# Product with V in column tiles of 32, softmax sums in a bank of their own

### What is the reference?

```
x: [16, 2048, 1024] f32      16 heads of 64
q, k, v = x @ Wq, x @ Wk, x @ Wv
attn    = softmax(q k^T / 65536)             per head, 2048 x 2048
x1      = layernorm(x + concat(attn v) @ WO)
xr, xk  = mix of x1 and x1 one token earlier, by mu_r, mu_k
out     = layernorm(x1 + sigmoid(xr @ Wr) * (relu(xk @ Wk)^2 @ Wv))
```

### What does the change do?

V lies in VTB without ones (128 columns per head pair). A block's product is eight matmuls of 32 output columns (one column tile each, four tiles across the array) into one bank, and eight more with 32 columns of ones into a bank DS, where tile c sums over 256 queries (head c // 2, half c % 2). ScalarE reads DS directly, and VectorE multiplies in eight 32x256 pieces, in two steps of four. The weight ring has 10 slots in place of 6; the planner's figures follow.

```diff
-NR = 6
-VW = 192
+NR = 10
+VW = 128
@@ plan
-        now["pe"] = max(now["pe"], at["exp", u, b]) + 0.98
+        now["pe"] = max(now["pe"], at["exp", u, b]) + 0.85
...
-            quota = 8.0 if heavy else 7.0 if chain and chain[0][0] == "WO" else 4.0
+            quota = 8.0 if heavy else 7.0 if chain and chain[0][0] == "WO" else 5.0 if u in (4, NU - 1) else 4.0
@@ tensor, "P"
-                        for half, pv in ((0, PVA), (1, PVB)):
-                            if j == 0 and heads:
-                                pe.wait_ge(pvb_ev if half else pva_ev, heads)
-                            for e in range(2):
-                                kt = 2 * j + e
-                                c = (kt * NHP + hp) * VW + 64 * half
-                                last = mm(pv[:, :], VTB[:, c:c + 128],
-                                          PB[:, pb + 1024 * e + 512 * half:pb + 1024 * e + 512 * half + 512],
-                                          kt == 0, kt == NKT - 1)
+                        if j == 0 and heads:
+                            pe.wait_ge(pv_ev, heads)
+                        for e in range(2):
+                            kt = 2 * j + e
+                            for c in range(4):
+                                v = (kt * NHP + hp) * VW + 32 * c
+                                w = pb + 1024 * e + 512 * (c // 2)
+                                mm(PV[32 * c:32 * c + 32, :], VTB[:, v:v + 32], PB[:, w:w + 512],
+                                   kt == 0, kt == NKT - 1, tp=(0, 32 * c))
+                        if j == 0 and heads:
+                            pe.wait_ge(ds_ev, heads)
+                        for e in range(2):
+                            kt = 2 * j + e
+                            for c in range(4):
+                                w = pb + 1024 * e + 256 * c
+                                last = mm(DS[32 * c:32 * c + 32, 0:256], ONE[:, :], PB[:, w:w + 256],
+                                          kt == 0, kt == NKT - 1, tp=(0, 32 * c))
@@ scalar, "N"
-                        act.activation(DN[0:64, :], TA[i][64:128, :], AF.Ln)
-                        act.wait_ge(pvb_ev, n[tok])
-                        act.activation(DN[64:128, :], TB[i][0:64, :], AF.Ln).then_inc(a_step, 1)
...
-                        act.activation(DN[:, :], DN[:, :], AF.Exp, scale=-1.0).then_inc(rec_done, 1)
+                        act.wait_ge(P_mm, n["P", tok[1], tok[2] * JB + JB - 1])
...
+                        act.activation(LD[:, :], DS[:, 0:256], AF.Ln).then_inc(ds_ev, 1)
...
+                        act.activation(RC[n[tok] % 2][:, :], LD[:, :], AF.Exp, scale=-1.0).then_inc(rec_done, 1)
@@ vector
-                own(dve.memset(bass.AP(VTB, 64, [[NKT * NHP * VW, 128], [VW, NKT * NHP], [1, 64]]), 1.0))
+                own(dve.memset(ONE[:, :], 1.0))
...
-                        dve.tensor_copy(TA[i][:, :], PVA[:, :]).then_inc(pva_ev, 1)
-                        dve.tensor_copy(TB[i][:, :], PVB[:, :]).then_inc(pvb_ev, 1)
+                        dve.tensor_copy(TA[i][:, :], PV[:, :]).then_inc(pv_ev, 1)
...
-                        dve.tensor_tensor(ABA[0:64, hp * QT:(hp + 1) * QT], TA[i][0:64, :], DN[0:64, :], ALU.mult)
-                        dve.tensor_tensor(ABA[64:128, hp * QT:(hp + 1) * QT], TB[i][64:128, :], DN[64:128, :],
-                                          ALU.mult).then_inc(norm_done, 1)
+                        for c in (2 * half, 2 * half + 1):
+                            w = 256 * (c % 2)
+                            for p in (64 * half, 64 * half + 32):
+                                inst = dve.tensor_tensor(ABA[p:p + 32, hp * QT + w:hp * QT + w + 256],
+                                                         TA[g % 2][p:p + 32, w:w + 256],
+                                                         RC[g % 2][32 * c:32 * c + 32, :], ALU.mult)
+                        inst.then_inc(norm_done, 1)
```

More of the change, by code:

```diff
@@ L148, in ready @@
         elif kind == "WO":
-            need = [("NM", grp[1], NHP - 1), ("XF", grp[1], grp[2] // 2)]
+            need = [("NM", grp[1], NHP - 1, 1), ("XF", grp[1], grp[2] // 2)]
         elif kind == "ST":
@@ L289, in product @@
         if j == JB - 1:
[L290 to L293, removed]
+            two = (u, hp - 2) if hp > 1 else (u - 1, hp + 6)
+            if two[0] >= 0:
+                until(("NM",) + two + (0,))
+                until(("NM",) + two + (1,))
             order.append(("N", u, hp))
-            at["pv"] = dve(now["pe"], 1.4)
-            at["rec", u, hp] = act(at["pv"], 1.85)
+            at["pv"] = dve(now["pe"], 0.7)
+            at["rec", u, hp] = act(now["pe"], 0.95)
             need = [("rec", u, hp)]
@@ L299, in product @@
                 need.append(("WO", u - 1, 7, 1 if u - 1 in SPLIT else FULL))
-            later.append((("NM", u, hp), need, 1.4))
+            for half in (0, 1):
+                later.append((("NM", u, hp, half), need + [("NM", u, hp, 0)] * half, 1.6))
     order += [("init",)] + [("WARM", i) for i in range(24)]
@@ L478, in build_nc @@
         TA = [sbt("ta0", [128, QT], F32), sbt("ta1", [128, QT], F32)]
-        TB = [sbt("tb0", [128, QT], F32), sbt("tb1", [128, QT], F32)]
-        DN = sbt("dn", [128, QT], F32)
+        LD = sbt("ld", [128, 256], F32)
+        RC = [sbt("rc0", [128, 256], F32), sbt("rc1", [128, 256], F32)]
         SF = sbt("sf", [128, QT], F32)
@@ L486, in build_nc @@
         ONES = sbt("ones", [128, 128], BF16)
+        ONE = sbt("one", [128, 32], BF16)
         MUS = sbt("musb", [128, 18], F32)
         SQ = [pst("psa", [128, 1024]), pst("psb", [128, 1024])]
-        PVA = pst("pspva", [128, 512])
-        PVB = pst("pspvb", [128, 512])
+        PV = pst("pspv", [128, 512])
+        DS = pst("psds", [128, 512])
         BANK = [pst("psg0", [128, 512]), pst("psg1", [128, 512])]
@@ L506, in build_nc @@
         exp_done, R_ev, R_done = sem("exp_done"), sem("R_ev"), sem("R_done")
-        rec_done, rstd_done, a_step = sem("rec_done"), sem("rstd_done"), sem("a_step")
+        ds_ev, rec_done, rstd_done, a_step = sem("ds_ev"), sem("rec_done"), sem("rstd_done"), sem("a_step")
         sq_done, scaled_done = sem("sq_done"), sem("scaled_done")
@@ L513, in build_nc @@
         mean_ev, var_ev = sem("mean_ev"), sem("var_ev")
-        pva_ev, pvb_ev, norm_done = sem("pva_ev"), sem("pvb_ev"), sem("norm_done")
+        pv_ev, norm_done = sem("pv_ev"), sem("norm_done")
         ysq_done, y2sq_done, apply_done = sem("ysq_done"), sem("y2sq_done"), sem("apply_done")
@@ L612, in _ @@
                                 elif kind == "WO" and oc == 0:
-                                    pe.wait_ge(norm_done, n["NM", u, NHP - 1])
+                                    pe.wait_ge(norm_done, n["NM", u, NHP - 1, 1])
                                 elif kind in ("R", "FK") and oc == 0:
@@ L688, in _ @@
                     elif kind == "N":
-                        i = n[tok] % 2
+                        act.wait_ge(P_mm, n["P", tok[1], tok[2] * JB + JB - 1])
                         if n[tok] > 1:
-                            act.wait_ge(norm_done, n[tok] - 1)
-                        act.wait_ge(pva_ev, n[tok])
-                        act.activation(DN[0:64, :], TA[i][64:128, :], AF.Ln)
-                        act.wait_ge(pvb_ev, n[tok])
-                        act.activation(DN[64:128, :], TB[i][0:64, :], AF.Ln).then_inc(a_step, 1)
-                        step += 1
-                        act.wait_ge(a_step, step)
-                        act.activation(DN[:, :], DN[:, :], AF.Exp, scale=-1.0).then_inc(rec_done, 1)
+                            act.wait_ge(rec_done, n[tok] - 1)
+                        act.activation(LD[:, :], DS[:, 0:256], AF.Ln).then_inc(ds_ev, 1)
+                        if n[tok] > 2:
+                            act.wait_ge(norm_done, 2 * (n[tok] - 2))
+                        act.wait_ge(ds_ev, n[tok])
+                        act.activation(RC[n[tok] % 2][:, :], LD[:, :], AF.Exp, scale=-1.0).then_inc(rec_done, 1)
                     elif kind == "LN":
@@ L794, in _ @@
                         src = BANK[place[tok]]
-                        dve.tensor_copy(
-                            bass.AP(VTB, c, [[NKT * NHP * VW, 128], [VW, 2], [128, 2], [1, 64]]),
-                            src[:, 0:256].rearrange("p (a b c) -> p a b c", a=2, b=2)).then_inc(V_ev, 1)
+                        dve.tensor_copy(VTB[:, c:c + 256], src[:, 0:256]).then_inc(V_ev, 1)
                     elif kind == "Q":
@@ L807, in _ @@
                         dve.wait_ge(P_mm, n["P", u, hp * JB + JB - 1])
-                        dve.tensor_copy(TA[i][:, :], PVA[:, :]).then_inc(pva_ev, 1)
-                        dve.tensor_copy(TB[i][:, :], PVB[:, :]).then_inc(pvb_ev, 1)
+                        if n[tok] > 2:
+                            dve.wait_ge(norm_done, 2 * (n[tok] - 2))
+                        dve.tensor_copy(TA[i][:, :], PV[:, :]).then_inc(pv_ev, 1)
                     elif kind == "NM":
```

(32 more changed lines are left out.)

### Where does the old version spend its time?

One profiled execution on the slowest core, in us unless ns is written; L12 is line 12 of the kernel. 1 busy time (PEld: TensorE's weight loads), 2 busy tenths in 40 slices (PEclk: granted clock), 3 DMA queues, 4 the chain that ended last, 5 costly groups with the idle time before them and its releaser, 6 DMA issues.

```text
span 1847.2 us, 32025 instructions; the slowest of 8 cores (1837.3 to 1847.2 us)
## 1 busy us (share of the span) xinstructions
PE 1684.7 (91%) x9418; PEld 775.5 (42%) x9583; DVE 1024.7 (55%) x1891; ACT 1282.4 (69%) x1543; POOL 86.2 (5%) x136
## 2 busy tenths in 40 slices
PE   6999998999999998999998999989998998898875
PEld 3444444443444332344343444543354434332554
DVE  3233336835594548464475553693669356845565
ACT  1465676788788867766656447778877887888543
POOL 2000000010000010001000000000100000000001
PEclk8999999999999999999999999999999999998998
DMA  9621235483423290223112214323442334231544
GB/s 159 143 58 14 62 72 140 115 166 120 132 75 98 75 210 20 79 61 112 52 47 80 69 36 136 99 88 90 114 121 81 95 107 125 63 89 57 162 135 149
DMA packets 92787, 180.36 MB, mean 98 GB/s; under 512 B 9680, under 2 KB 17872, under 8 KB 92624
## 3 DMA queue, kind: packets, MB, share of 16 engines
q1 hardware_dynamic: 66960, 121.67, 22.0%
q0 software_dynamic: 25664, 56.63, 14.8%
HBM read 169.88 MB, written 31.46 MB: 109 GB/s over the span
## 4 chain that ended last, share of the span: by engine, by line
PE 67%; DVE 11%; ACT 9%; issue 9%; DMA 3%; DVEq 0%; POOL 0%; ACTq 0%; SPq 0%; POOLq 0%
PE psg L556 36%; PE pspva L556 11%; PE pspvb L556 9%; PE psa L556 7%; PE psb L556 5%; ACT pb L686 4%; DMA xtb<-xT 2%; DVE sb L873 1%; DMA wsc<-wr 1%; DVE sa L855 1%; ACT sg L716 1%; ACT sg L714 1%; DVE sf L905 1%; DVE xka L883 1%; DVE ta L808 1%
## 5 line engine op out<-in xcount | busy, mean ns | idle before, releaser
L686 ACT ACTIVATE pb<-psa 128x1024 bf16<-128x1024 f32 x512 | 522.3, 1020 | 391.9 <-PE psa L556 385.4
L686 ACT ACTIVATE pb<-psb 128x1024 bf16<-128x1024 f32 x512 | 521.1, 1018 | 0.0
L556 PE MATMUL psg<-xtb,wr 128*128 128x512 bf16 (+1 forms) x1446 | 346.4, 374 | 17.3 <-DVE sf L919 6.4
L556 PE MATMUL pspva<-pb,vtb 128*128 128x512 bf16 x941 | 295.2, 389 | 25.5 <-DVE ta L808 12.3
L556 PE MATMUL pspvb<-pb,vtb 128*128 128x512 bf16 x998 | 303.9, 384 | 1.2 <-issue 0.2
L556 PE MATMUL psa<-qtb,ktb 64*128 64x512 bf16 x1024 | 201.4, 390 | 26.1 <-ACT pb L686 24.5
L556 PEld LDWEIGHTS psg<-xtb,wr 128*128 128x128 bf16 x1472 | 144.1, 99 | 182.2 <-issue 28.7
L556 PE MATMUL psb<-qtb,ktb 64*128 64x512 bf16 x1024 | 197.8, 381 | 21.4 <-ACT pb L686 18.9
L556 PE MATMUL psg<-xra,wr 128*128 128x512 bf16 (+1 forms) x688 | 155.1, 361 | 15.9 <-ACT sg L714 13.8
L556 PEld LDWEIGHTS pspvb<-pb,vtb 128*128 128x128 bf16 x1024 | 100.3, 99 | 126.9 <-issue 11.2
L556 PE MATMUL psg<-xka,wr 128*128 128x256 bf16 (+1 forms) x890 | 131.3, 293 | 9.2 <-DVE xka L886 2.7
(11 more groups left out here) (56 smaller groups left out, 1526.4 us busy)
## 6 DMA issues: line engine op xcount, KB each, us to landing
wr<-wsc SPq DMA_DIRECT2D x408, 256.0 KB, 2.7
y<-xT POOLq DMA_DIRECT2D x32, 512.0 KB, 6.7
wr<-wts POOLq DMA_DIRECT2D x56, 256.0 KB, 5.2
wsc<-wr SPq DMA_DIRECT2D x56, 256.0 KB, 3.9
outT<-y POOLq DMA_DIRECT2D x28, 512.0 KB, 5.2
xtb<-xT POOLq DMA_DIRECT2D x8, 1024.0 KB, 29.7
outT<-y POOLq DMA_DIRECT2D x8, 256.0 KB, 3.4
musb<-mus SPq DMA_DIRECT2D x1, 9.0 KB, 1.8
```

The lines of the kernel that those rows point to most:

```text
L556: return pe.matmul(out, lhsT, rhs, start=start, stop=stop, tile_position=tp, skip_group_check=True)
L686: act.activation(PB[:, pb + 1024 * e:pb + 1024 * (e + 1)], SQ[e][:, :], AF.Exp, scale=SCALE).then_inc(exp_done, 1)
```

### What were the times without the change?

| | |
|---|---|
| time, median of 3 | 1847.81 us |
| profiled execution, its time / span | 1848.75 / 1847.2 us |
| TensorE busy | 1684.7 us (91%) |
| weight loads | 775.5 us (42%) |
| VectorE busy | 1024.7 us (55%) |
| ScalarE busy | 1282.4 us (69%) |
| chain that ended last | PE 67%, DVE 11%, ACT 9%, issue 9%, DMA 3% |
| mean granted TensorE clock of the slowest core | 0.979 |

### What happened to the run time?

Faster: a run takes 2.4% less time than it did.

The changed kernel takes 0.9761 of the time before, 95% interval 0.9731 to 0.9791: faster, by about 44 us of 1848. The executions that the ratio counts took 1803.90 and 1805.12 us, against 1846 to 1848 before. (The median over all four, 1851.61 us, includes two in which the cores of one die ran at a lower granted clock, which the ratios leave out; those of the experiments still count some in which a few cores had 0.96 to 0.97, so the difference between the fastest executions stands beside them.)

A forecast was written before the change was run, and what follows sets the result against it. TensorE was taken to set the pace in attention, ScalarE where no projection fills in. About 59 us saved on the path, a few more from ring and constants, a few back for VectorE: 1790 us, 8 in 10 between 1745 and 1850.

The forecast's parts named there:

- the shorter product with V on TensorE: Each block's product with V on TensorE falls from 0.88 to some 0.77 us, 56 us over 512 blocks.
- the three quarters that the forecast had put on the path: Share of TensorE's 56 us saved in the products with V that was counted as shortening the kernel's path.
- The feared case: Sixteen small products per block go at weight-load pace, 1.55 us, giving about 2190 us; slower by over 2% had 0.18.
- the shorter reciprocal: ScalarE swaps three 0.63 us passes per head pair for two of half the columns: 67 us less, a quarter on the path.
- take a few back: VectorE's longer multiply, some 80 us more work mostly hidden at 55% busy, costs a few us on the path.
- The weight ring of ten slots: Ten weight slots, together with the shorter constants at the start, give a few us more.
- the shorter constants at the start: Shorter constants at the kernel's start, together with ten weight slots, give a few us more.
- the two main terms: Path savings of three quarters of TensorE's 56 us and a quarter of ScalarE's 67, about 59 us.

### Why the prediction held, and which term it lacked

The forecast was 1790 us, faster by 3%; the kernel took 1804, faster by 2.4%. The mechanism was right; one term, the length of the end, was missing.

The main cause is the shorter product with V on TensorE. The forecast counted on four column tiles streaming together, as the half-array score matmuls do, plus one more change of the array's shape: 0.77 us per block instead of 0.88. The trace shows 0.77, over 512 blocks 56 us. With 0.11 us of TensorE work put back into each block (one more round of four 256-column matmuls) the kernel took 1.001 of the time before, where the changed one takes 0.976: the 56 us of added stream cost 46 us by the ratios and 39 between the fastest executions, on either side of the three quarters that the forecast had put on the path (42).

On the column tiles the Trainium skill, "TensorE: Matmul & The Clock Gate", Part 3, has a measured 2.38 times the speed for three tiles of 32 columns. Here the tiles gave more: two rounds of four follow each other in 0.44 us, 0.22 per round, the time of one full matmul. The Trainium skill, "TensorEngine Tiling (Array Packing)", Key Properties, says that a change of tiling mode drains the engine. The trace agrees in that there is a gap, 0.09 us between the end of a score pair's stream and the start of the product (the product starts 0.31 us after the pair, which streams for 0.22).

The feared case, sixteen small products at the pace of their weight loads (1.55 us a block), did not come: a load still takes 94 to 97 ns, but eight of them lie within 0.12 us.

ScalarE was expected to be relieved of 67 us by the shorter reciprocal; it lost 69 in these passes (120.7 to 51.8 us). A quarter, 17 us, was put on the path. With a pass of 1.04 us per head pair put back the kernel took 0.990 of the time before, that is 26 us (interval 18 to 34, set against 0.9761), and 17 between the fastest executions. The size was about right.

VectorE was expected to get 80 us more work (it got 81) and to "take a few back". No such cost was measured: with its multiplies halved, 115 us less work, the kernel took 0.9768 of the time before, no different from 0.9761. The interval, 0.9716 to 0.9820, leaves room for a few, so the step is neither shown nor refuted.

The weight ring of ten slots and the shorter constants at the start were to give a few more. The constants gave next to nothing: the first product starts at 31.9 us, before at 32.2. With the ring set back to six slots two executions took 1813.7 and 1820.1 us, 10 to 16 us more; two are too few to fix the size.

The sum of the two main terms, 59 us, is roughly what the stretch of blocks lost: its last product but one starts 66 us earlier (1647.0 us, 1713.3 before). What the forecast lacked is the end. From that product on the kernel takes 156.6 us instead of 133.9. The change also altered the figures by which the planner places the work (times of the product, the copy, the reciprocal and the multiplies, and how late the multiplies may come), and with them the order. The kernel works through eight units (0 to 7) of 64 blocks each, and the output projection and feed-forward of one unit, its chain, fill TensorE between the blocks of the next. The last matmul of unit 6's chain, a sum for its second normalization, moved in the planned order from block 54 to block 63 of unit 7's blocks 0 to 63. Before, that normalization, the store of its output (10.25 us in the chain of the changed kernel) and the load of the next input (5.96) lay almost wholly under blocks; now, for the last unit, nothing covers them. This was tested: with more fill per block in units 6 and 7 alone, which puts that matmul back to block 55, the end took 133.7 us, units 6 and 7 took the same as in the changed kernel (361.9 and 361.0), and the kernel took 0.964 of the time before, some 22 us less. Its 1781 to 1790 us are close to the forecast's 1790. With the 0.11 us per block put back the end was still 161 us long on the core looked at, so it is the order of the work that lengthened it and not the product's shape.

Which figure moved the matmul can be worked out with `plan` alone, without the chip. With the old time of the reciprocal in the changed kernel's planner (1.85 us in place of 0.95) it stands at block 53; with the old time of the product (0.98 in place of 0.85) it stays at 63. So it is the reciprocal's time, and not the product's, that moved it; no run on the chip made this one edit.

The separately measured parts need not add up to the measured gain. By the ratios, 46 for TensorE and 26 for ScalarE less 22 at the end make 50 of 44, without the ring. Between the fastest executions, 39, 17 and 10 for the ring less 23 make 43 of 43. That the forecast missed by only 14 us with a term of 22 missing is in part luck: the stretch of blocks gave 7 us more than its two main terms had, and no run shows which term holds them.

### What carries over to other kernels?

A product whose matmuls carry constant columns beside the data can be split by column tiles, and two rows of the timeline, with half-array matmuls running in pairs, were enough to price it here. When a statically planned kernel gets faster in its inner blocks, look at where the plan's new costs put the end of each side chain: the serial piece behind it (normalize, store, load) has to end before the next unit's blocks run out, and in the last unit whatever slips is paid in full. More fill is not free either: raised in all units, it ran into a queue of 1 MB loads and the kernel lost 14 to 25 us; raised in the last two units alone it won 22.

### What did the runs show of the hardware that was not expected?

VectorE's multiply took its time by columns and not by partitions. One of 32 partitions of 256 columns took 416 ns; with the multiplies halved, one of 64 partitions of 256 took the same (416 ns in the median, 404 to 423). One of 64 partitions of 512 columns took 677 ns, and a copy of 128 partitions of 512 takes 690. Cut into eight pieces of 32 x 256, a fourth of the elements each costs well over half of the time.

Weight loads of column tiles run under the matmuls ahead of them, though both use the same rows and the same four column tiles: the loads for the sums start at 1005.22 us, while the product with V streams until 1005.43. The full-array products before the change did the same (loads at 1002.13 us under a product that streams from 1001.90 to 1002.35).
